# First loads and products of a two-layer kernel reordered

## The diff under test

SP asks for the first adapter's weights, the first half of the base weights, the second batch's activations and adapter weights, and then the second half of the base weights; ScalarE asks for the first batch's activations. In TensorE's step 1 the base product of batch 0 comes after the condition of batch 1. On VectorE, the last five operations of the angles' chain move behind the low parts of the base weights (`sine_rest`), the rope factors move to the end of step 1 (`factors`), and in step 1 the low half of the condition comes ahead of the router. On ScalarE the two sines move behind the weights' copy and the router's exponential behind them. On GpSimd the addition of the bias to the residual moves ahead of the rope table.

```diff
@@ -340,12 +340,11 @@

             _, adapters = nc.values_load_multi_w_load_instructions(
                 t["ids"][0:1, B * NPP:B * NPP + 2], engines=[sp.engine], min_val=0, max_val=ADAPTERS - 1)
-            for u in two:
-                sp.dma_start(xt[u][:, :], flat(t["xt"][u:u + 1])).then_inc(s_xt[u], 16)
-                sp.dma_start(wc[u][:, :], flat(t["adapter_w"][bass.ds(adapters[u], 1)])).then_inc(s_wc[u], 16)
-                if u == 0:
-                    for j in two:
-                        sp.dma_start(w0[:, 2 * j:2 * j + 2, :], t["w0"][:, 2 * j:2 * j + 2, :]).then_inc(s_w0[j], 16)
+            sp.dma_start(wc[0][:, :], flat(t["adapter_w"][bass.ds(adapters[0], 1)])).then_inc(s_wc[0], 16)
+            sp.dma_start(w0[:, 0:2, :], t["w0"][:, 0:2, :]).then_inc(s_w0[0], 16)
+            sp.dma_start(xt[1][:, :], flat(t["xt"][1:2])).then_inc(s_xt[1], 16)
+            sp.dma_start(wc[1][:, :], flat(t["adapter_w"][bass.ds(adapters[1], 1)])).then_inc(s_wc[1], 16)
+            sp.dma_start(w0[:, 2:4, :], t["w0"][:, 2:4, :]).then_inc(s_w0[1], 16)
             sp.dma_start(lora_b[:, :], t["lora_b"]).then_inc(s_lora, 16)
             sp.dma_start(page_i[:, :], t["page_of_row"]).then_inc(s_pages, 16)
             sp.dma_start(seq_i[:, :], t["seq"]).then_inc(s_seq, 16)
@@ -430,8 +429,6 @@
             pe.wait_ge(ev["zst_out"], st.past(-3))
             nc.tensor.transpose(zt_bank[:, 0:S], zs[:, :], ident[:, :]).then_inc(ev["zt_put"], 1)

-        if st.fixed and st.value == 1:
-            base_product()
         if st.has(-2, B) and not (st.fixed and st.value == 2):
             adapter_transpose()
         if st.has(0, B):
@@ -478,7 +475,7 @@
             first_projections(nc, shared, 1, last_adapter_and_queries).then_inc(ev["proj"], 1)
         elif st.has(-2, B):
             adapter_product()
-        if st.has(-1, B) and not last_base and not (st.fixed and st.value == 1):
+        if st.has(-1, B) and not last_base:
             base_product()
         if last_base:

@@ -501,6 +498,7 @@
     act.dma_start(small[:, :], t["small_rows"].partition_broadcast(128)).then_inc(s_rows, 16)
     act.dma_start(ints[:, :], t["ints"].partition_broadcast(128)).then_inc(s_rows, 16)
     act.dma_start(shared.ids[:, :], t["ids"]).then_inc(s_ids, 16)
+    act.dma_start(xt[0][:, :], flat(t["xt"][0:1])).then_inc(s_xt[0], 16)
     for s in shared.by_engine["act"]:
         act.sem_inc(s, 1)
     act.wait_ge(s_rows, 32)
@@ -554,8 +552,7 @@
         if st.fixed and st.value == B + 1:
             table_stores()
             stores()
-        if st.fixed and st.value == 1:
-            router_exp()
+        def waves():
             act.wait_ge(s_sin, 1)
             nc.scalar.activation(sin[:, :, :], angle[:, :, :], ACT.Sin).then_inc(s_sin, 1)
             act.wait_ge(s_sin, 3)
@@ -569,7 +566,9 @@
             nc.scalar.copy(w_hi[:, bass.ds(st.number(lambda v: v * WC), WC)], raw[p][:, :]).then_inc(ev["w_hi_a"], 1)
         if not (st.fixed and st.value == B + 1):
             table_stores()
-        if st.has(-1, B) and not (st.fixed and st.value in (1, B)):
+        if st.fixed and st.value == 1:
+            waves()
+        if st.has(-1, B) and not (st.fixed and st.value == B):
             router_exp()
         if st.fixed and st.value == B + 1:

@@ -633,6 +632,12 @@
             nc.gpsimd.tensor_tensor(w_lo[:, at], raw[p][:, :], w_hi[:, at].bitcast(F32),
                                     ALU.subtract).then_inc(ev["w_lo_a"], 1)
         if st.has(-1, B):
+            if st.fixed and st.value == 1:
+                pool.wait_ge(s_wide, 16)
+            q = st.parity(-1)
+            pool.wait_ge(s_xn[q], st.loads(-1))
+            nc.gpsimd.tensor_tensor(xn[q][:, :], xn[q][:, :], bias0, ALU.add).then_inc(ev["xb_out"], 1)
+        if st.has(-1, B):

             if st.fixed and st.value == 1:
                 pool.wait_ge(s_sin, 4)
@@ -646,12 +651,6 @@
                     last = nc.gpsimd.tensor_tensor(table[:, k, j], factor[:, k, j],
                                                    wave[:, bass.ds(b, 1), :].to_broadcast([128, 2, half]), ALU.mult)
             last.then_inc(ev["rope_out"], 1)
-        if st.has(-1, B):
-            if st.fixed and st.value == 1:
-                pool.wait_ge(s_wide, 16)
-            q = st.parity(-1)
-            pool.wait_ge(s_xn[q], st.loads(-1))
-            nc.gpsimd.tensor_tensor(xn[q][:, :], xn[q][:, :], bias0, ALU.add).then_inc(ev["xb_out"], 1)
         if st.fixed and st.value == B:

             pool.wait_ge(ev["rope_out"], st.past(-1))
@@ -725,6 +724,8 @@
             chain(nc.vector.scalar_tensor_tensor(out=cos[:, :, :], in0=turns[:, :, :], scalar=-part,
                                                  in1=cos[:, :, :], op0=ALU.mult, op1=ALU.add))

+    def sine_rest():
+
         chain(nc.vector.tensor_scalar(turns[:, :, :], angle[:, :, :], 0.5 / PI, ROUND_INT, ALU.mult, ALU.add))
         chain(nc.vector.tensor_scalar(turns[:, :, :], turns[:, :, :], -ROUND_INT, None, ALU.add))
         for part in TWO_PI_PARTS:
@@ -736,6 +737,8 @@
         nc.vector.tensor_scalar(angle[:, :, :], angle[:, :, :], PI_IN, -PI_IN, ALU.min, ALU.max).then_inc(s_sin, 1)
         chain(nc.vector.tensor_scalar(turns[:, :, :], cos[:, :, :], PI / 2, PI_IN, ALU.add, ALU.min))
         nc.vector.tensor_scalar(turns[:, :, :], turns[:, :, :], -PI_IN, None, ALU.max).then_inc(s_sin, 1)
+
+    def factors():

         for k, scale in ((0, SCALE), (1, 1.0)):
             w1, w2 = (norm_w[:, k * D + lo:k * D + lo + half] for lo in (0, half))
@@ -751,6 +754,7 @@
         dve.wait_ge(s_w0_hi, c + 1)
         at = slice(c * L0COLS, (c + 1) * L0COLS)
         nc.vector.tensor_tensor(w0_lo[:, at], w0[:, c, :], w0_hi[:, at].bitcast(F32), ALU.subtract).then_inc(s_w0_lo, 1)
+    sine_rest()

     def body(st):
         p, q = st.parity(), st.parity(-1)
@@ -780,8 +784,7 @@
             nc.vector.tensor_tensor(ct_lo[p][:, :], ct_bank[p][:, :], ct_hi[p][:, :].bitcast(F32),
                                     ALU.subtract).then_inc(ev["ct_lo_out"], 1)

-        base_first = st.fixed and st.value == 1
-        if st.has(0, B) and not base_first:
+        if st.has(0, B):
             condition_lo()
         if st.fixed and st.value == 0:
             angles_in_range()
@@ -808,8 +811,6 @@
                                            scalar=rtotal[:, :],
                                            in1=alpha[:, :].unsqueeze(2).to_broadcast([128, NE, RK]),
                                            op0=ALU.mult, op1=ALU.mult).then_inc(ev["zs_out"], 1)
-        if base_first:
-            condition_lo()
         if last_base:
             first_sum()
             dve.wait_ge(ev["kc_hi"], step_done(0))
@@ -835,6 +836,8 @@
             dve.wait_ge(ev["kn_hi"], step_done(0))
             nc.vector.tensor_tensor(shared.kt_lo[:, L:KEYS], shared.ring[0][:, 0:S], shared.kt_hi[:, L:KEYS].bitcast(F32),
                                     ALU.subtract).then_inc(ev["kn_lo"], 1)
+        if st.fixed and st.value == 1:
+            factors()
         if st.fixed and st.value == 1:
             dve.wait_ge(s_seq, 16)
             chain(nc.vector.tensor_copy(seq_of[:, :], seq_i[:, :]))
@@ -1427,7 +1430,6 @@
             last.then_inc(ev["norm"], 1)
         if st.has(1, STEPS) and not (st.fixed and st.value == FIRST):
             values_split(1)
-
     def quantise(b):

         pool.wait_ge(ev["step_out"], finished(b))
```

## The program it belongs to

```python
# layer 0: a per-batch adapter matrix, then a base product with 16 low-rank experts, 4 of them active
c = einsum('bij,bkj->bik', x, weight[adapter_ids])            # "condition", x is (8, 128, 512)
y = einsum('bth,oh->bto', c, W_base) + b_base
z = einsum('bth,erh->bter', c, lora_A[active])
logits = (einsum('bth,eh->bte', c, router_W) + router_b)[..., active]
alpha = softmax(log(domain_prior[active] + 1e-12) + logits)
x = x + y + einsum('bteo,bte->bto', einsum('bter,eor->bteo', z, lora_B[active]) * 2.0, alpha)

# layer 1: attention with a paged cache: 32 query heads, 8 key heads, 512 cached keys and 128 new ones
q, k, v = x @ Wq.T, x @ Wk.T, x @ Wv.T                        # rmsnorm, then rope at seqlen + position
o = softmax(mask(q @ k_all.T * SCALE)) @ v_all
a = o @ Wo.T
# then a Hadamard rotation, a float8 quantisation of each row, a product with weight_q, and the residual
x = x + (quantise(fwht(a)) @ weight_q.T) * sx * scales + bias
```

## Baseline

| | |
|---|---|
| time, median of 3 | 1215.32 us (1214.3 to 1215.32) |
| the profiled execution's own time | 1217.67 us |
| its span | 1215.0 us |
| mean granted clock of TensorE | 0.996 |
| busy share: PE, PEld, DVE, ACT, POOL | 98%, 86%, 80%, 61%, 78% |
| chain that ended last: share of PE | 89% |

### One profiled run, no edit

How to read it: one execution, slowest core, us unless ns; L and a number is a source line. 1 busy time by engine, 2 the same in 40 slices (tenths; PEclk the granted TensorE clock), 3 DMA queues, 4 the chain that set the end, 5 groups by cost and what they waited for, 6 DMA issues and landing times.

```text
span 1215.0 us, 30311 instructions
## 1 busy us (share of the span) xinstructions
PE 1188.5 (98%) x7096; PEld 1044.5 (86%) x7096; DVE 974.4 (80%) x2200; ACT 742.3 (61%) x1994; POOL 948.5 (78%) x1115
## 2 busy tenths in 40 slices
PE   6998999999999999999999999999999999999997
PEld 6897888888888888888888888888888888888886
DVE  6547888888888888888888888888888888888776
ACT  3326666666666666666666666666666666666642
POOL 1887888788888788887888878888878888788745
PEclk8999999999999999999999999999999999999999
DMA  6877444444444444434444344444444443443113
GB/s 259 321 248 245 128 115 105 120 124 120 118 107 115 127 122 123 112 104 123 123 121 119 104 117 125 122 117 111 110 127 121 124 113 105 121 122 97 37 36 104
DMA packets 203657, 155.22 MB, mean 128 GB/s; under 512 B 157161, under 2 KB 157290, under 8 KB 202610
## 3 DMA queue, kind: packets, MB, share of 16 engines
q1 hardware_dynamic: 191968, 130.35, 38.6%
q0 software_dynamic: 8192, 16.79, 4.7%
q10 hardware_dynamic: 3474, 7.81, 1.7%
HBM read 144.35 MB, written 10.51 MB: 127 GB/s over the span
## 4 chain that ended last, share of the span: by engine, by line
PE 89%; DVE 1%; issue 1%; DMA 1%; POOL 0%; ACT 0%; SPq 0%; POOLq 0%; DVEq 0%
PE slot L1079 18%; PE ring_pair L1003 11%; PE slot L157 7%; PE slot L159 7%; PE slot L158 7%; PE o_bank L157 6%; PE o_bank L158 6%; PE o_bank L159 6%; PE wo_bank L157 5%; PE wo_bank L159 5%; PE wo_bank L158 5%; PE ring_pair L1106 2%; PE slot L1136 1%; PE slot L1137 1%; DMA x1ts<-x1t_scratch 1%
## 5 line engine op out<-in xcount | busy, mean ns | idle before, releaser
L183 POOL DMA_INDIRECT vraw<-in_v_rows,rows x256 | 252.1, 985 | 116.0 <-issue 61.8
L1220 ACT CAST pt_hi<-ring_pair 128x512 fp32r<-128x512 f32 x320 | 187.3, 586 | 185.9 <-PE ring_pair L1003 184.9
L1425 POOL TENSOR_SCALAR prob<-prob,rsum 128x640 f32<-128x640 f32 x256 | 228.1, 907 | 50.0 <-DVE rsum L1544 49.8
L1290 ACT ACTIVATE prob<-score,nbias,rms 128x640 f32<-128x640 f32 x256 | 236.3, 923 | 42.1 <-DVE nbias L1538 41.8
L1466 DVE TENSOR_TENSOR pt_lo<-ring_pair,pt_hi 128x512 fp32r<-128x512 f32 x320 | 218.9, 684 | 40.7 <-ACT pt_hi L1220 40.5
L1534 DVE CUSTOM_DVE_ANT_0 score<-slot,mask 128x640 f32<-128x640 f32 x256 | 208.2, 813 | 1.5 <-PE slot L1079 1.5
L1003 PE MATMUL ring_pair<-ident,prob 128*128 128x128 f32 x1280 | 191.5, 272 | 0.6 <-POOL prob L1425 0.6
L1003 PEld LDWEIGHTS ring_pair<-ident,prob 128*128 128x128 f32 x1280 | 156.9, 141 | 35.6 <-POOL prob L1425 1.0
L157 PE MATMUL slot<-w_hi,x1ts 128*128 (+1 forms) x512 | 178.3, 348 | 1.0 <-DMA x1ts<-x1t_scratch 1.0
L159 PE MATMUL slot<-w_hi,x1ts 128*128 (+1 forms) x512 | 173.0, 338 | 0.0
L158 PE MATMUL slot<-w_lo,x1ts 128*128 (+1 forms) x512 | 172.8, 338 | 0.0
(11 more groups left out here) (201 smaller groups left out, 2629.0 us busy)
## 6 DMA issues: line engine op xcount, KB each, us to landing
x1ts<-x1t_scratch SPq DMA_DIRECT2D x62, 512.0 KB, 3.7
raw<-in_weights SPq DMA_DIRECT2D x71, 320.0 KB, 2.9
mask<-mask_scratch SPq DMA_DIRECT2D x64, 320.0 KB, 3.3
kraw<-in_k_pages SPq DMA_DIRECT2D x1024, 16.0 KB
rope<-rope_scratch SPq DMA_DIRECT2D x64, 256.0 KB, 3.0
wc<-in_adapter_w SPq DMA_DIRECT2D x8, 1024.0 KB, 7.7
vraw<-in_v_rows,rows POOLq DMA_INDIRECT x256
x1t_scratch<-x1t ACTq DMA_DIRECT2D x5, 512.0 KB, 4.9
```

The source lines that it names most:

```text
L183: nc.gpsimd.indirect_dma_start(vraw[:, c, :], None, t["v_rows"], bass.IndirectOffsetOnAxis(rows[:, c:c + 1], 0)).then_inc(s_v, 16)
L1220: nc.scalar.copy(pt_hi[u][:, :], ring[kt % 2][:, :]).then_inc(ev[f"pt_hi_out{kt}"], 1)
L1290: nc.scalar.activation(prob[i0][:, h, :], score[h % 2][:, :], ACT.Exp, bias=nbias[:, h:h + 1], scale=rms[i0][:, h:h + 1], accum_out=psum_r ...
L1425: last = nc.gpsimd.tensor_scalar(prob[i0][:, h, :], prob[i0][:, h, :], rsum[:, h:h + 1], 1.0, ALU.mult, ALU.mult)
```

## Measured

The edit hardly moved the run time (+0.34%).

The changed kernel takes 1220.06 us (median of 19 runs, 1217.3 to 1221.76); the kernel before, beside it, takes 1215.56 us (1213.63 to 1218.08). The ratio is 1.0034, 95% interval 1.0028 to 1.0040, so the change costs 4.1 us (3.4 to 4.9). The profiled execution took 1221.2 us, its span is 1218.3 us. The forecast was 1215.0 us with 1218.2 as the upper bound.

A forecast was written before the change was run, and what follows sets the result against it. TensorE was taken to bound this part; a base product ending 0.6 us later minus 0.8 us given back came to about nothing, so 1215.0 us, range 1211.6 to 1218.2.

The forecast's parts named there:

- The chain that was forecast: Front of kernel: late second half of base weights, then reduction, first condition's low half, idle TensorE, low clock for base product.
- the reduction: VectorE, after the low parts near 17.3 us: three long steps of 3.48 us, one stretched; low half near 22 to 23.5.
- the end of the base product: TensorE, batch 0: 5 to 6.5 us at the low clock, ending near 28.7 us, 0.6 us later than before.
- the kernel before always pays the low clock: TensorE, batch 0's base product before the change: taken as 17.94 to 24.41 us at the lower clock, granted 0.50.
- what the next step gives back: One step on: bias add leaving its place behind the rope table returns most of the 0.8 us scaled-sums wait.
- the earlier start: TensorE, first two condition products: both some 0.5 us earlier, as the first activations leave SP's queue.

## Looking back

### Why the forecast of no change was wrong

The change let batch 1's condition run ahead of batch 0's base product, split the loads of the base weights around batch 1's loads, and moved five operations of VectorE's sine reduction behind the low parts of those weights. The forecast was 1215.0 us against 1215.3 before; it measured 1.0034 times the kernel before, 4.1 us slower.

**The main cause.** The moved reduction stands ahead of the low half of the first condition on VectorE, and behind the second half of the base weights, which now lands only at 15.7 us and landed near 12 before. It ran from 17.96 to 24.44 us, and TensorE stood idle for 6.1 us ahead of the base product, where it had waited 2.8 us before. With the reduction alone put back ahead of the low parts the kernel took 1212.38 us, 8 us less than the changed kernel and 4.0 less than the one before, its base product starting at 18.55 instead of 25.27. With both halves of the weights loaded together instead, it took 1211.95 us. The reduction moved alone into the kernel before cost 1.5 us, with a gap of 3.7 us ahead of the base product. So it is the pair that costs.

**The chain that was forecast was the right one, its sizes were not.** The forecast named the reduction behind the late half, the low half of the condition behind the reduction, the idle TensorE and the low clock after it, and each was there. The step that failed is when the base product ends: it was put 0.6 us behind the kernel before and came 3.6 us behind its trace.

**Mis-sized: the reduction.** The low half was put at 22 to 23.5 us and the gap at 4 to 5; it was done at 25.16 and the gap was 6.1. The forecast had the stretching row in hand, a 0.43 us operation that took 1.80 beside GpSimd, and allowed for about one such stretch. GpSimd ran three operations beside the five, of 1.54, 1.76 and 1.71 us, and VectorE lost 3.4 us to them. Two of the three the change itself had put there, one of them the addition of the bias that the forecast counted only as a gain; beside it a step of 0.69 us took 1.63. With GpSimd held back until the low half was done, the five took 3.1 us instead of 6.5 and the kernel 1215.1 us. No run took the addition of the bias alone away. The second half of the weights also landed 0.7 us later than put, at 15.7.

**Mis-sized: the end of the base product.** At the low clock it took 6.4 us, where 5 to 6.5 was forecast. It started at 25.27 and ended at 31.70, not at 28.7. That is 3.6 us behind the trace of before, and the forecast had said 0.6.

**Wrong: the kernel before always pays the low clock.** The forecast set the two kernels' base products against each other as if that of before ran at the low clock, for 6.45 us as in its one trace. Three more traces of it showed 3.7, 3.7 and 5.2 us. By the mean of the four, 4.8 us, a usual launch of before is 1.7 us ahead of that trace, while the changed kernel, with its gap of 6.1 us, had the low clock for the whole base product. That is how a difference of 2.5 us through the attention, and 3.3 at the end, between the first two traces goes with 4.1 us between the medians; this last sum rests on four traces and is an estimate. The Trainium skill, "TensorE: Matmul & The Clock Gate", section "What's actually happening", says that how many matmuls run cold at a kernel's start varies from run to run; here the same was seen after a short gap, in the four traces of one kernel.

**Right: what the next step gives back.** The bias addition ahead of the rope table was to remove most of a 0.8 us wait; the wait is gone and the lag fell from 3.7 to 2.7 us there. VectorE had stood 2.90 us for that addition in the kernel before and stood for it no more. **Wrong, and small: the earlier start.** The first condition was to start 0.5 us earlier, as its activations left SP's queue; it started at 9.42 us, within the 8.86 to 9.43 of the kernel before, and at 8.95 to 9.53 in the four variants of the changed kernel.

**What it cost in all**, from the traces: the later start, inside its scatter, 0.4 us; the longer gap 3.3; given back 1.0; so 2.7, of which 2.5 arrive in the attention. Beside a usual launch of before the base product's low clock comes on top. With TensorE kept at work through the gap the base product took 3.7 us and the kernel 1217.59 us: some 2.5 of the changed kernel's microseconds are the clock alone.

### What to carry to other kernels

Work moved off one wait lands on the engine's in-order queue somewhere else: before moving it, ask which later operation of that engine then stands behind both it and its new predecessor, and when that predecessor's data lands. Ask too what the same change starts earlier on the other engines: here two GpSimd operations came to run beside the chain that TensorE waited for. Filling an idle stretch on TensorE pays only if what comes next is ready at its end; here two orders that each kept that true gained 4 us with the same idea. Where a fall of the clock hangs on a gap of about 3 us, read it from several traces, since one shows only one outcome.

### What the hardware showed that was not expected

- In six traces TensorE stood idle for 2.2 to 3.7 us ahead of the base product. The clock fell in three (after 2.2, 2.8 and 3.7 us) and stayed high in three (2.4, 3.1 and 3.2 us). In the changed kernel, after 6.1 us, it had fallen.
- Twenty matmul instructions added once, ahead of the attention, went with 0.4% fewer matmuls over 800 us of unchanged code at the same granted clock (4762 against 4781), most of it between two matmuls of the projections. With 48 added in the changed kernel no such drift was seen. The cause stays open.
- Three three-operand steps of VectorE on 128x512 values took 2.14 us with GpSimd still and 4.34 us beside two of its operations.
